# Patches moved into the first experts' phase; the third attention phase mixed by token, without GpSimd arithmetic

### What is the reference?

```python
def rmsnorm(x, g, eps=RMS_EPS):
    var = jnp.mean(jnp.square(x), axis=-1, keepdims=True)
    return x * jax.lax.rsqrt(var + eps) * g
...
h = rmsnorm(embeds, g_res)                    # embeds = layernorm(x)
h = jnp.einsum('bld,ed->ble', h, W_in) + b_in
h_patch = rmsnorm(patch_embeds, g_init)       # patch_embeds = ctx_2048, cut to 128 of 256 features
return _hnet_depool(h, h_patch, patch_lens)   # running sum with decay over patches, one row per token
...
x = x + _L2_xattn_ref(_layernorm(x, axis=-1), ctx_2048, mask_BxS2_if0, ...)
x = x + _L2_ffn_ref(_layernorm(x, axis=-1), ...)   # 8 experts, top 2
```

### What does the change do?

The patches are made in the first experts' phase: the context is loaded a group at a time, VectorE takes its mean and variance, GpSimd works out the scale and multiplies, and the rows are stored to DRAM. The third attention phase loads them from there. In that phase the products are taken with the operands exchanged, so that the sums stand by token in PSUM; the transposition back and its eviction are gone, and the bias comes by a matmul with one row. The norms of the tokens and the roots of their scales go to ScalarE, the rest of the scales to VectorE, and GpSimd keeps only gathers and scatters. The order in which VectorE takes arrivals, updates and routing is changed as well.

```diff
-def plain_experts_phase(core, cfg, io, loaded, out=None, lens=None):
+def plain_experts_phase(core, cfg, io, loaded, out=None, lens=None, gain=None):
...
         plugs = Plugs(core, *lens, sb) if lens else None
+        patches = Patches(core, *gain, sb) if gain else None
...
+                if patches and i % GT == 2 and i // GT < GROUPS:
+                    patches.take_in(dve, i // GT)
...
+            if patches:
+                for g in range(GROUPS):
+                    patches.make(pool, g)
...
+            if patches:
+                for g in range(2):
+                    patches.load(sp, g)
...
+                if patches and s < GROUPS:
+                    patches.store(sp, s)
+                    if s + 2 < GROUPS:
+                        patches.load(sp, s + 2)
...
+class Patches:
+    def __init__(self, core, gain, loaded, sb):
+        self.core, self.gain, self.loaded = core, gain, loaded
+        self.ctx = sb("patch_ctx", [P, 2, GT, CTX])
+        self.stats = sb("patch_stats", [P, 2, GT, 6])
+        self.mv = sb("patch_mv", [P, 2, GT, 2])
+        self.scale = sb("patch_scale", [P, 2, GT])
+        self.rows = sb("patch_rows", [P, 2, GT, D])
+        self.done, self.at = core.depool_signals.done, core.depool_signals.at()
+
+    def load(self, sp, g):
+        sp.wait_ge(self.done["patched"], self.at["patched"] + g - 1)
+        sp.dma_start(self.ctx[:, g % 2, :, :],
+                     self.core.dram["ctx_tok"].rearrange("(t p) f -> p t f", p=P)[:, g * GT:(g + 1) * GT, :])\
+            .then_inc(self.core.ctx_in[g % 2], 16)
+
+    def take_in(self, dve, g):
+        V, b = self.core.nc.vector, g % 2
+        dve.wait_ge(self.core.ctx_in[b], (g // 2 + 1) * 16)
+        dve.wait_ge(self.done["patched"], self.at["patched"] + g - 1)
+        for t in range(GT):
+            ins = V.bn_stats(self.stats[:, b, t, :], self.ctx[:, b, t, :])
+        ins.then_inc(self.done["ctx_stats"], 1)
+        dve.wait_ge(self.done["ctx_stats"], self.at["ctx_stats"] + g + 1)
+        for t in range(GT):
+            ins = V.bn_aggr(self.mv[:, b, t, :], self.stats[:, b, t, :])
+        ins.then_inc(self.done["ctx_measured"], 1)
+
+    def make(self, pool, g):
+
+        G, b = self.core.nc.gpsimd, g % 2
+        done, step = self.done["patch_step"], self.at["patch_step"] + 5 * g
+        scale = self.scale[:, b, :]
+        if g == 0:
+            for s, v in self.loaded:
+                pool.wait_ge(s, v)
+        pool.wait_ge(self.done["ctx_measured"], self.at["ctx_measured"] + g + 1)
+        if g >= 2:
+            pool.wait_ge(self.core.patches_out, (g - 1) * 16)
+        G.tensor_tensor(scale, self.mv[:, b, :, 0], self.mv[:, b, :, 0], ALU.mult).then_inc(done, 1)
+        pool.wait_ge(done, step + 1)
+        G.tensor_tensor(scale, scale, self.mv[:, b, :, 1], ALU.add).then_inc(done, 1)
+        pool.wait_ge(done, step + 2)
+        G.tensor_scalar(scale, scale, RMS_EPS2, None, ALU.add).then_inc(done, 1)
+        pool.wait_ge(done, step + 3)
+        G.tensor_tensor(scale, scale, self.core.minus_half[:, :], ALU.pow).then_inc(done, 1)
+        pool.wait_ge(done, step + 4)
+        for t in range(GT):
+            ins = G.tensor_scalar(self.rows[:, b, t, :], self.ctx[:, b, t, 0:D], self.scale[:, b, t:t + 1], None, ALU.mult)
+        ins.then_inc(done, 1)
+        pool.wait_ge(done, step + 5)
+        G.tensor_tensor(self.rows[:, b, :, :], self.rows[:, b, :, :],
+                        self.gain.unsqueeze(1).broadcast_to([P, GT, D]), ALU.mult).then_inc(self.done["patched"], 1)
+
+    def store(self, sp, g):
+        sp.wait_ge(self.done["patched"], self.at["patched"] + g + 1)
+        sp.wait_ge(self.core.patches_out, g * 16)
+        sp.dma_start(self.core.patches.rearrange("(t p) d -> p t d", p=P)[:, g * GT:(g + 1) * GT, :],
+                     self.rows[:, g % 2, :, :]).then_inc(self.core.patches_out, 16)
+        if g == GROUPS - 1:
+            sp.wait_ge(self.core.patches_out, GROUPS * 16)
+
+    def ends_phase(self):
+        self.core.ctx_loads += GROUPS // 2
+        values = self.core.depool_signals.values
+        values["ctx_stats"] += GROUPS
+        values["ctx_measured"] += GROUPS
+        values["patch_step"] += 5 * GROUPS
+        values["patched"] += GROUPS
+
...
-        never = sb("never", [P, TILES // CHUNKS, S])
...
-        ctx_sb = sb("ctx", [P, 2, GT, CTX])
-        squares = sb("squares", [P, CTX])
-        ssq = sb("ssq", [P, GT])
-        msq = sb("msq", [P, GT])
...
-        scale_c = sb("scale_c", [P, GT])
+        norm_bias = sb("norm_bias", [P, TILES])
...
-        y_sb = sb("y_sb", [P, GN])
...
-        t_ps = pb("t_ps", [P, GN])
...
+        def scales_up_to(g):
+
+            return max(1, g - first_here + 2)
...
-            tokens = core.dram["ctx_tok"].rearrange("(t p) f -> p t f", p=P)
+            patches = core.patches.rearrange("(t p) d -> p t d", p=P)
             for g in range(GROUPS):
-                sp.wait_ge(done["patches"], at["patches"] + g - 1)
-                sp.dma_start(ctx_sb[:, g % 2, :, :], tokens[:, g * GT:(g + 1) * GT, :]).then_inc(core.ctx_in[g % 2], 16)
+                sp.wait_ge(done["patches_mixed"], at["patches_mixed"] + g - 1)
+                sp.dma_start(patch[:, g % 2, :, :], patches[:, g * GT:(g + 1) * GT, :]).then_inc(core.ctx_in[g % 2], 16)
...
+            def mix_patches(g):
+                pe.wait_ge(done["updated"], at["updated"] + g - 1)
+                pe.wait_ge(core.ctx_in[g % 2], (g // 2 + base + 1) * 16)
+                pe.wait_ge(done["spread"], at["spread"] + g * GT * CHUNKS // TILES + 1)
+                mmul(y_ps[:, g % 2, :], core.top_row[:, :], io["b_in"], start=True, stop=False)
+                for t in range(GT):
+                    mm = mmul(y_ps[:, g % 2, t * P:(t + 1) * P], spread_m[:, g * GT + t, :], patch[:, g % 2, t, :],
+                              start=False, stop=False)
+                mm.then_inc(done["patches_mixed"], 1)
+
             def mix(g):
                 pe.wait_ge(done["xt_ready"], at["xt_ready"] + g + 1)
-                pe.wait_ge(done["patches"], at["patches"] + g + 1)
-                pe.wait_ge(done["spread"], at["spread"] + g * GT * CHUNKS // TILES + 1)
-                pe.wait_ge(done["y_out"], at["y_out"] + g - 1)
                 for t in range(GT):
-                    to = y_ps[:, g % 2, t * P:(t + 1) * P]
-                    mmul(to, w_in[:, :], xt[:, g % 2, t * P:(t + 1) * P], start=True, stop=False)
-                    mm = mmul(to, patch[:, g % 2, t, :], spread_m[:, g * GT + t, :], start=False, stop=True)
+                    mm = mmul(y_ps[:, g % 2, t * P:(t + 1) * P], xt[:, g % 2, t * P:(t + 1) * P], w_in[:, :],
+                              start=False, stop=t == GT - 1)
                 mm.then_inc(done["mixed"], 1)
-
-            def turn_y(g):
-                pe.wait_ge(done["y_out"], at["y_out"] + g + 1)
-                pe.wait_ge(done["updated"], at["updated"] + g)
-                for t in range(GT):
-                    mm = nc.tensor.transpose(t_ps[:, t * P:(t + 1) * P], y_sb[:, t * P:(t + 1) * P], core.ident[:, :])
-                mm.then_inc(done["y_turned"], 1)
 
             for s, v in loaded:
                 pe.wait_ge(s, v)
             turn_x(0)
+            mix_patches(0)
             for g in range(GROUPS + 2):
+                if g >= 2:
+                    dispatch.turn(pe, g - 2)
                 if g + 1 < GROUPS:
                     turn_x(g + 1)
                 if g < GROUPS:
                     mix(g)
                 if g >= 2:
-                    dispatch.turn(pe, g - 2)
-                if 1 <= g <= GROUPS:
-                    turn_y(g - 1)
-                if g >= 2:
                     dispatch.logits(pe, g - 2)
+                if g + 1 < GROUPS:
+                    mix_patches(g + 1)
                 if g - 2 in unit_ended_by:
                     dispatch.ranks(pe, unit_ended_by[g - 2])
 
...
-
-            def y_out(g):
-                act_eng.wait_ge(done["mixed"], at["mixed"] + g + 1)
-                act_eng.wait_ge(done["y_turned"], at["y_turned"] + g)
-                A.activation(y_sb[:, :], y_ps[:, g % 2, :], ACT.Identity, bias=io["b_in"]).then_inc(done["y_out"], 1)
 
-            def squares_of(g):
-                act_eng.wait_ge(core.ctx_in[g % 2], (g // 2 + base + 1) * 16)
-                act_eng.wait_ge(done["msq"], at["msq"] + g)
+            def norm(g):
+                act_eng.wait_ge(done["scale_x"], at["scale_x"] + scales_up_to(g))
+                act_eng.wait_ge(done["x_turned"], at["x_turned"] + g - 1)
                 for t in range(GT):
-                    A.activation(squares[:, :], ctx_sb[:, g % 2, t, :], ACT.Square, accum_out=ssq[:, t:t + 1])\
-                        .then_inc(done["square_step"], 1)
-                    act_eng.wait_ge(done["square_step"], at["square_step"] + g * GT + t + 1)
-
-            def roots(g):
-                act_eng.wait_ge(done["msq"], at["msq"] + g + 1)
```

(137 more changed lines are left out.)

### What does the profiler show before the change?

The page is one execution under the profiler, slowest core; times in us unless marked ns, Lnnn a source line. Parts: engine busy times, 40 slices in busy tenths (PEclk is TensorE's granted clock), DMA queues, the critical chain, the costliest instruction groups (busy, mean ns, idle before and its releaser), DMA issues. The chain is left out here.

```text
span 1642.8 us, 47975 instructions
## 1 busy us (share of the span) xinstructions
PE 1352.8 (82%) x16850; PEld 1134.1 (69%) x16850; DVE 1070.1 (65%) x3213; ACT 763.1 (46%) x2095; POOL 634.7 (39%) x861
## 2 busy tenths in 40 slices
PE   5999499699999999999499992451896599999766
PEld 4887389577877778777369952450896377777566
DVE  4888553266667667766457656762555599998554
ACT  2555255344444443444036525440443488888433
POOL 2465500412323443422430057576001645644526
PEclk9999789899999999999799995675899699999778
DMA  9950111253444310000013317211232221211142
GB/s 340 383 163 16 33 55 49 58 217 151 175 176 162 150 51 16 31 15 5 24 56 103 94 44 205 69 52 50 75 94 73 56 81 37 59 41 41 45 122 72
DMA packets 122328, 153.49 MB, mean 93 GB/s; under 512 B 24415, under 2 KB 106338, under 8 KB 116592
## 3 DMA queue, kind: packets, MB, share of 16 engines
q1 hardware_dynamic: 106480, 121.77, 22.1%
q0 software_dynamic: 13024, 27.46, 5.4%
q10 hardware_dynamic: 2592, 1.20, 0.3%
HBM read 68.28 MB, written 82.53 MB: 92 GB/s over the span
## 5 line engine op out<-in xcount | busy, mean ns | idle before, releaser
L252 POOL DMA_INDIRECT slots<-carried,dest x160 | 157.4, 984 | 62.5 <-issue 44.5
L1833 PEld LDWEIGHTS l1a_t_ps<-l1a_ctx,s_l1a_w_k 128*128 128x128 f32 x1024 | 118.2, 194 | 25.1 <-issue 25.1
L1833 PE MATMUL l1a_t_ps<-l1a_ctx,s_l1a_w_k 128*128 128x128 f32 x1024 | 124.2, 280 | 0.0
L1823 PE MATMUL l1a_vo_ps<-s_l1a_w_v,l1a_ctx 128*64 128x512 f32 x512 | 116.9, 598 | 0.0
L517 POOL DMA_INDIRECT l3a_y_back<-answers,back x64 | 64.3, 1004 | 135.6 <-DMA answers<-y_sb 119.6
L1932 ACT ACTIVATE l1a_kt<-l1a_t_ps,s_l1a_null_k 128x512 f32<-128x512 f32 x64 | 44.1, 688 | 129.1 <-PE l1a_t_ps L1833 129.1
L2732 ACT ACTIVATE l3a_probs<-l3a_s_ps,l3a_least 128x128 f32<-128x128 f32 x384 | 102.6, 407 | 2.0 <-DVE l3a_least L2806 1.9
L242 POOL TENSOR_SCALAR carried<-carried,mean_var,rstd 128x128 f32<-128x128 f32 x96 | 84.5, 888 | 5.2
L2624 PEld LDWEIGHTS l3a_t_ps<-ident,l3a_probs 128*128 128x128 f32 x512 | 59.6, 147 | 36.3 <-issue 21.8
L2725 ACT ACTIVATE l3a_pt<-l3a_t_ps 128x512 f32<-128x512 f32 x128 | 71.2, 609 | 26.0 <-PE l3a_t_ps L2624 25.2
L2806 DVE TENSOR_REDUCE l3a_least<-l3a_s_ps 128x8 f32<-128x1024 f32 x64 | 74.7, 1209 | 9.8 <-PE l3a_s_ps L2637 9.7
(11 more groups left out here) (465 smaller groups left out, 3801.2 us busy)
## 6 DMA issues: line engine op xcount, KB each, us to landing
last_slots<-l1a_zeros SPq DMA_DIRECT2D x33, 1064.0 KB, 6.9
slots<-l0a_zeros SPq DMA_DIRECT2D x8, 2112.0 KB, 13.0
xs<-slots SPq DMA_DIRECT2D x181, 64.0 KB
answers<-y_sb SPq DMA_DIRECT2D x43, 256.0 KB, 2.3
xs<-last_slots SPq DMA_DIRECT2D x39, 133.0 KB
l0a_ctx<-in_ctx_t SPq DMA_DIRECT2D x32, 128.0 KB, 7.3
l1a_ctx<-in_ctx_t SPq DMA_DIRECT2D x32, 128.0 KB
l2d_ctx<-in_ctx_tok SPq DMA_DIRECT2D x8, 512.0 KB, 6.5
```

The costliest lines, as they stand in the source:

```text
L252: core.nc.gpsimd.indirect_dma_start(core.table[:, :], bass.IndirectOffsetOnAxis(ap=core.dest[:, k, i:i + 1], axis=0), self.sent_rows[:, i, ...
L1823: mm = mmul(vo_ps[h * S:(h + 1) * S, b, :, :], ctx_sb[:, i % SLOTS, half, b * S:(b + 1) * S], io["w_v"][:, half, h * 512:(h + 1) * 512], s ...
L1833: mm = mmul(bank_of("keys", i, half)[:, c * P:(c + 1) * P], io["w_k"][:, part, col:col + P], ctx_sb[:, i % SLOTS, part, :], start=(part == ...
```

### What were the times without the change?

| | |
|---|---|
| Median of 3 runs | 1648.13 us (1647.55 to 1650.47) |
| The profiled execution's own time | 1644.55 us |
| Its span in the profile | 1642.8 us |
| TensorE busy | 1352.8 us (82%) |
| VectorE busy | 1070.1 us (65%) |
| ScalarE busy | 763.1 us (46%) |
| GpSimd busy | 634.7 us (39%) |
| Mean granted TensorE clock | 0.905 of full speed |

### What was expected?

The prediction took GpSimd's chain of gathers and scatters to set the third attention phase's end. Scatters 25 us earlier and 2 us more in the first experts' phase gave -23 us, 1625 us, range 1617 to 1638 us.

### Did it help?

Faster: a run takes 0.96% less time than it did.

| | before | changed |
|---|---|---|
| Median | 1647.84 us (1647.37 to 1650.47, 4 runs) | 1631.03 us (1628.69 to 1632.56, 4 runs) |
| Profiled execution, own time | 1644.55 us | 1630.00 us |
| Its span in the profile | 1642.8 us | 1628.2 us |

The ratio is 0.9904, with a 95% interval of 0.9887 to 0.9920: the change makes the kernel 16.8 us faster, where 23 us were forecast.

The account below looks back on a forecast made before the run.

Parts of the forecast that it names:

- 2 us for the first experts' phase: First experts' phase: VectorE's statistics should hide behind TensorE; 2 us more were allowed.
- the sums by token only add margin: Third attention phase: second transposition and its eviction leave each group, off GpSimd's path; only margin, no time of its own.
- the scatters then start when the gathers end: Third attention phase, GpSimd: gathers end near 1037.5 us and scatters start then, 25 us earlier than before.
- the first unit's destinations near 1030 us: Third attention phase: VectorE routes the first unit behind the third gathered group; its places are there by about 1030 us.
- the 12.5 us that the prediction allowed: Third attention phase: from the third group's gathers ending near 1017.5 us to the first unit's places by about 1030 us.
- the 9.4 us estimated: First experts' phase: GpSimd's work on one group of patches takes 9.4 us, 75 us for eight groups, within its idle time.
- The strongest way to the other side: First experts' phase: GpSimd needs 19 us per group, holds VectorE up, phase grows some 47 us, 1670 us; slower had 0.03.
- the 3.8 us of the estimate: First experts' phase: GpSimd's gain product for one group of patches, estimated at 3.8 us within the group's 9.4 us.

### Why was the prediction right, and where its sizes were off?

**The main cause.** In the third attention phase the time is set by one chain on GpSimd: 40 gathers of the experts' answers, then 64 scatters of the new tokens, which start when VectorE has the first destinations ready. The change shortens the stretch from GpSimd's first instruction there to the end of its last scatter from 157.8 us to 138.2 us. The other differences between the traces sum to +4.9 us, so this stretch is the gain. The prediction named this chain and both reasons: GpSimd loses its scale work, and VectorE routes the first unit of tiles before it takes in the last arrivals.

Its sum was -25 us for this stretch and +2 us for the first experts' phase, -23 us. In the traces these two are -19.6 us and +4.6 us, and the rest of the kernel +0.3 us: -14.7 us between the two traces, -16.8 us between the medians. Both steps missed in the same direction; neither hid the other.

**What each part is worth.** With VectorE's order of before put back alone the kernel takes 1636.80 us and the stretch is 145.2 us. So without the new order the change takes off 12.6 us: the gathers' waits and stops for scales, and the 1.45 us for which the second unit waited in before. The new order takes off the other 7.0 us. The parts need each other: with GpSimd's scale work put back alone, on constants, the stretch is 153.9 us and the kernel takes 1644.28 us, 0.9994 of before. VectorE then takes the arrivals late, and GpSimd waits for each of them in program order, 10.5 us for the last. The first scatter waited 14.3 us behind the gathers with the old order, as 14.5 us in before, although sums by token and finished patches were in place. These did not shorten that wait by themselves; that the sums by token only add margin, as the prediction had it, fits.

**The step that was too large: "the scatters then start when the gathers end", 25 us.** It measured 19.6 us. The prediction put the first unit's destinations near 1030 us, ahead of the gathers' end. They came at 1041.3 us, 2.2 us after the gathers' end, and those of the second unit came late again, by 5.2 us. (In the kernel before, too, the scatters did not quite run back to back, as the prediction read them: the second unit waited 1.45 us.) The error was to date the routing by the end of the gathers it follows (1017.5 us forecast, 1019 us in the trace) and not by VectorE's program. There every gathered group but the first is taken in only behind the wait for the router's logits of an earlier group, 4.1 to 5.2 us at three of the first four groups, and the third one was taken in 12 us after its last gather was issued. With arrivals moved ahead of that wait, and nothing else changed, the first destinations come 13.9 us behind the third group's gathers, near the 12.5 us that the prediction allowed. No scatter waits, the stretch is 131.2 us (26.6 us less than before) and the kernel takes 1624.63 us, 22.1 us less than the kernel before measured beside it.

**The step that was too small: 2 us for the first experts' phase.** The prediction priced GpSimd's work on the patches and let VectorE's statistics of the context hide behind TensorE, for 2 us. From first to last transposition the phase grew by 4.6 us. On GpSimd the price was on the safe side: 5.8 us for a group instead of the 9.4 us estimated. It was the statistics that did not hide: with these 14 us of VectorE's work replaced by a memset the phase was 81.5 us, against 82.2 us before and 85.9 to 87.5 us in the four traces that have them. VectorE is busy 66% of that phase in the changed kernel, but at tiles 8 to 17 of its loop it also makes the pieces of a table from the patch lengths (`Plugs`), and behind these the next groups' inputs are late: TensorE's two waits for them grew from 0.8 and 1.8 us to 3.7 and 2.0 us. In all its waits for VectorE grew by 3.6 us, and the same 641 matmuls of the phase took 0.9 us longer in sum; behind the longest wait the granted clock was 0.50 for 2.1 us, where it had been 1.00. Without the statistics these waits are still 1.1 us longer than before; what that last part comes from stays open.

**The strongest way to the other side did not come about.** It asked for 19 us of GpSimd time for a group of patches, so that GpSimd would hold VectorE up; the group took 5.8 us.

**What stays open.** From the end of the scatters to the fourth experts' phase the changed kernel takes 2.4 us longer, in code that the change does not touch. The stretches of 40 us of the fourth attention phase in which the granted clock differs, before and changed (columns: stretch, length, busy and instructions of each engine, granted clock, DMA):

```profile
1400.00:1440.00 40.00, 38.34 (x572) 30.23 (x564) 36.81 (x97) 33.18 (x102) 29.10 (x39) 0.96 0.23 64
...
1480.00:1520.00 40.00, 38.73 (x614) 30.71 (x613) 34.30 (x87) 33.85 (x106) 15.28 (x22) 0.96 0.15 40
```

```profile
1382.60:1422.60 40.00, 38.48 (x556) 30.41 (x555) 36.00 (x95) 32.55 (x101) 29.25 (x39) 0.91 0.25 64
...
1462.60:1502.60 40.00, 38.77 (x556) 30.82 (x556) 33.91 (x85) 32.46 (x101) 16.01 (x23) 0.91 0.15 41
```

The clock there is 0.91 where it was 0.96. Why, no run tells. The four kernels with one further edit took 427.8 to 429.3 us for the same part, against 427.1 us in the one trace of before, which is too little to tell an effect of the change from scatter.

### What carries over to other kernels?

When work is moved so that a chain may start earlier, date the start by the program order of the engine that releases it, wait by wait, and not by when its inputs land; here waits of 4 to 5 us stood ahead of ready work that itself takes 3.9 us (1030.95 to 1034.80 us in the changed kernel). Two engines that wait for each other in program order are best changed together: of 19.6 us the kernel without VectorE's new order kept 12.6 us, and the kernel without GpSimd's relief 3.9 us. And in a phase bound by one engine, look for room on another at the tiles in which that other has extra work already, not at its share of the phase: here 66% busy was not room enough.

### What did the hardware show that was not expected?

In the first experts' phase a weight copy on VectorE that starts during a product of two inputs on GpSimd ends only behind it. The timeline of the changed kernel there:

```profile
222.59 0.43 DVE L1131 COPY l0f_w_here<-w_in 128x512 f32 x1
...
222.81 1.33 POOL L2237 TENSOR_TENSOR l0f_patch_rows<-l0f_patch_rows,s_l2d_g_init 128x512 f32<-128x512 f32 x1
223.34 1.08 DVE L1131 COPY l0f_w_here<-w_in 128x512 f32 x1 [0.33 <-issue]
...
258.52 1.27 POOL L2237 TENSOR_TENSOR l0f_patch_rows<-l0f_patch_rows,s_l2d_g_init 128x512 f32<-128x512 f32 x1
258.85 1.22 DVE L1131 COPY l0f_w_here<-w_in 128x512 f32 x1 [0.75 <-DVE l0f_wrap L2167]
```

The weight copy that began ahead of the product takes 0.43 us, as without one; the next one, 0.53 us after the product's start, takes 1.08 us and ends at 224.42 us, 0.28 us behind the product's end at 224.14 us. Six copies of this trace stand as single rows that start during such a product, from 0.02 to 1.01 us behind its start; all six end 0.27 to 0.29 us behind its end and take 0.53 to 1.52 us. The Trainium skill's page "SBUF — State Buffer", section "Who interferes with whom", says that a copy in a two-port mode and a GpSimd instruction share one pair of ports, and that whoever comes second is blocked for the whole instruction. These rows agree with it in that the copy ends only behind the product, 0.65 us late; why what is left behind the product's end is shorter than the copy's own 0.43 us, they do not show.

GpSimd's product of 128x512 took 1.28 us, a third of the 3.8 us of the estimate, which is four times the 0.956 us of its 128x128 scalings in the rows before. Those subtract and multiply; the scalings of the patches, with one operation, take 0.65 us. The Trainium skill's "GPSIMD Engine Reference", section "Elementwise — side-by-side cycle accounting", gives about 2.6 cycles for an element with two inputs; at its 1.2 GHz that is an estimate of 1.1 us, nearer than scaling small pieces up.
